# A fused attention and top-p expert kernel: woT's product inside step 0, router columns scaled on ScalarE, second routing part reordered, GpSimd's gathers ahead of its wait

### What does this kernel compute?

```python
# layer 1: gated linear attention, b=2, T=1024, D=256, H=8, chunks of 128
x = L0_attn_x
h = layernorm(x)
q = h @ Wq; k = h @ Wk * scaling
gk = log_sigmoid(h @ Wkg1 @ Wkg2 + bkg2) / 16
v = h @ Wv; g = h @ Wg + bg
# per head and chunk: S_t = exp(gk_t) * S_{t-1} + k_t^T v_t;  o_t = q_t S_t
o = chunked_gla(q, k, v, gk)
o = (o - mean(o)) / sqrt(var(o) + 1e-5)          # per head
x = x + (silu(g) * o) @ Wo
# layer 2: top-p mixture of 8 experts, I=512
h = layernorm(x)
probs = softmax(h @ router_w.T)
w = probs kept in falling order until their sum exceeds 0.9 (with the first that exceeds)
for e in range(8):
    out += (silu(h @ gate_w[e].T) * (h @ up_w[e].T)) @ down_w[e].T * w[:, e:e+1]
x = x + out
```

### What was edited?

woT (Wo turned by TensorE) is copied by ScalarE within step 0, its product with the router columns is computed behind step 0's projection of k, into pX, and ScalarE copies the result into wo; before, the product stood between steps 0 and 1, in pZ, and VectorE copied it. ScalarE makes std by an Exp (before: VectorE's reciprocal) and scales the router columns of x behind each step's out_scale (before: VectorE, ahead of gate_out). In the second routing part VectorE computes probabilities, ranks and kept weights before it normalises the last chunk and splits slots into place and tile, and TensorE counts kept tokens (count_kept(1)) before the last first_hidden. GpSimd's block 1 stands outside the loop in the old order; from block 2 on the gather is issued before the wait for the last scatter.

```diff
--- before.py
+++ after.py
@@ -181,7 +181,7 @@
         pTurn = pX[:].rearrange("p (k b i) -> p k b i", k=KD, b=NB)
         pUpdate = pZ[:, 272:272 + NB * 2 * DV].rearrange("p (b c) -> p b c", b=NB)
         pV = (pVY, pZ); pYStep = (pVY, pX); pYLastStep = (pQK, pGate)
-        pMean = pVY[:, 0:E]; pWoT = pO[:].rearrange("p (k n) -> p k n", k=KD); pWoRw = pZ[:, 400:400 + KD * E].rearrange("p (k c) -> p k c", k=KD)
+        pMean = pVY[:, 0:E]; pWoT = pO[:].rearrange("p (k n) -> p k n", k=KD); pWoRw = pX[:, 0:KD * E].rearrange("p (k c) -> p k c", k=KD)
 
         def count(value):
             return isinstance(value, int) and value <= 0
@@ -371,18 +371,25 @@
             gather(2)
             scatter(0)
             gather(3)
+            e.wait_ge(S["scattered"], 32)
+            e.sem_inc(S["scatter_turn"], 1)
+            gather(1 + AHEAD)
+            scatter(1)
             e.wait_ge(S["starts_d"], 1)
             last_block = e.value_load(starts[0:1, E + 1:E + 2], min_val=MINB * E - 1, max_val=MAXB * E - 1)
-            with e.Fori(1, last_block) as b:
+            with e.Fori(2, last_block) as b:
+                gather(b + AHEAD)
                 e.wait_ge(S["scattered"], 32 * b)
                 e.sem_inc(S["scatter_turn"], 1)
-                gather(b + AHEAD)
                 scatter(b)
             for u in range(2):
                 e.wait_ge(S["last_y_d"], u + 1)
                 e.indirect_dma_start(out=sums[:, :], out_offset=bass.IndirectOffsetOnAxis(ap=idx_last[:, u:u + 1], axis=0),
                                      in_=ybuf_last[:, u * D:(u + 1) * D], in_offset=None, compute_op=ALU.add,
                                      bounds_check=TOK - 1, oob_is_err=False).then_inc(S["scattered"], 16)
+
+        def std_part(m):
+            return [p for p, c in enumerate(stat_parts) if c.start <= m < c.stop][0]
 
         @block.scalar
         def _(e):
@@ -409,6 +416,7 @@
                 e.activation(log_var[:, :, chunks], mean_var[:, :, chunks, 1], ACT.Ln, bias=eps_col[:]).then_inc(S["log_var_d"], 1)
                 e.wait_ge(S["log_var_d"], part + 1)
                 e.activation(rstd[:, :, chunks], log_var[:, :, chunks], ACT.Exp, scale=-0.5).then_inc(S["rstd_d"], 1)
+                e.activation(std[:, :, chunks], log_var[:, :, chunks], ACT.Exp, scale=0.5).then_inc(S["std_d"], 1)
             e.wait_ge(S["eps_c"], 1)
             input_scale(0, stat_parts[0])
 
@@ -508,6 +516,12 @@
                         e.wait_ge(S["update_ps"], n + 1)
                     e.activation(v[:, 0, :], pV[0][:, 0:D], ACT.Copy)
                     e.activation(v[:, 1, :], pV[1][:, 0:D], ACT.Copy).then_inc(S["v_d"], 1)
+
+                def logits_from_x():
+                    e.wait_ge(S["v_ps"], nxt + 1)
+                    e.wait_ge(S["std_d"], std_part(nxt) + 1)
+                    for b in range(NB):
+                        e.activation(logits[:, NB * nxt + b, :], pV[b][:, D:DX], ACT.Copy, scale=std[:, b, nxt:nxt + 1]).then_inc(S["lg_x_d"], 1)
 
                 def out_scale():
                     e.wait_ge(S["var_ps"], n + 1)
@@ -543,7 +557,10 @@
                     input_scale(2, stat_parts[2])
                 if attend:
                     gate_logs()
-                else:
+                if attend and count(n):
+                    e.wait_ge(S["wo_rw_steps"], 1)
+                    e.activation(woT[:], pWoT, ACT.Copy).then_inc(S["wo_rw_steps"], 1)
+                if not attend:
                     weight_hi(wkg_hi, wkg, "wkg_d")
                     weight_hi(wg_hi, wg, "w_g")
                 decay_logs()
@@ -555,6 +572,9 @@
                     row_scale(prv)
                 if attend:
                     gate_sigmoid()
+                if attend and count(n):
+                    e.wait_ge(S["wo_rw_steps"], 3)
+                    e.activation(wo[:, :, D:DX], pWoRw, ACT.Copy).then_inc(S["wo_rw_steps"], 1)
                 decays()
                 if route:
                     route_exp(0)
@@ -569,9 +589,8 @@
                 take_v()
                 if attend:
                     out_scale()
+                logits_from_x()
             act_step(-1, False, True, False, scale=(1, stat_parts[1]))
-            e.wait_ge(S["wo_rw_steps"], 1)
-            e.activation(woT[:], pWoT, ACT.Copy).then_inc(S["wo_rw_steps"], 1)
             act_step(0, True, True, False)
             input_scale(3, stat_parts[3])
             act_step(1, True, True, True)
@@ -798,13 +817,6 @@
                 for b in range(NB):
                     e.tensor_scalar(x2n_of(i)[:, b, :], x2_of(i)[:, b, :], own(negmean2, i)[:, b:b + 1], own(rstd2, i)[:, b:b + 1], ALU.add, ALU.mult).then_inc(S["x2n_d"], 1)
 
-            def logits_from_x(m):
-                e.wait_ge(S["v_d"], m + 1)
-                e.wait_ge(S["std_d"], std_part(m) + 1)
-                for b in range(NB):
-                    e.tensor_scalar(logits[:, NB * m + b, :], pV[b][:, D:DX], std[:, b, m:m + 1], None, ALU.mult).then_inc(S["lg_x_d"], 1)
-
-
             def logits_from_out(i, y):
                 e.wait_ge(S["lg_x_d"], NB * i + NB)
                 for b in range(NB):
@@ -817,15 +829,6 @@
                 c = slice(NB * i, NB * i + NB)
                 e.tensor_tensor(logits[:, c, :], logits[:, c, :], own(rstd2, i)[:].unsqueeze(2).broadcast_to([P, NB, E]), ALU.mult).then_inc(S["lg_d"], 1)
 
-
-            def std_part(m):
-                return [p for p, c in enumerate(stat_parts) if c.start <= m < c.stop][0]
-
-
-            def input_std(part):
-                c = stat_parts[part]
-                e.wait_ge(S["rstd_d"], part + 1)
-                e.reciprocal(std[:, :, c], rstd[:, :, c]).then_inc(S["std_d"], 1)
 
             def weight_lo(dst, src, hi, nth):
                 e.wait_ge(S["weight_hi_d"], nth)
@@ -1055,7 +1058,6 @@
                     block_weights(0, 0, True)
                     e.wait_ge(S["xhi_d"], 1)
                     e.tensor_tensor(flat_of(xnT_lo), pEarlyX[:], flat_of(xnT_hi).bitcast(F32), ALU.subtract).then_inc(S["xlo_d"], 1)
-                    normalise2(n)
                     return
                 if attend and count(n):
                     split_x()
@@ -1101,12 +1103,8 @@
                     early_keep()
                     route_compare(0, ALU.is_equal)
                     route_compare(0, ALU.is_gt)
-                logits_from_x(nxt)
                 if attend:
                     gate_out()
-                if attend and count(n):
-                    e.wait_ge(S["wo_rw_steps"], 3)
-                    e.tensor_copy(wo[:, :, D:DX], pWoRw).then_inc(S["wo_rw_steps"], 1)
             normalise_chunk(0, 0)
             normalise_chunk(1, 0)
             e.wait_ge(S["wkg_ps"], 1)
@@ -1121,17 +1119,12 @@
             weight_lo(wq_lo, wq, wq_hi, 1)
             weight_lo(wk_lo, wk, wk_hi, 2)
             e.wait_ge(S["w_b"], 32)
-            input_std(0)
             vec_step(-1, False, True, False, look=stat_parts[1])
-            input_std(1)
             weight_lo(wg_lo, wg, wg_hi, 4)
             e.wait_ge(S["x_rest"], 16 * NB)
             input_stats(stat_parts[2])
-            input_std(2)
             vec_step(0, True, True, False, ahead=True, last_look=stat_parts[3])
-            input_std(3)
             vec_step(1, True, True, True, ahead=True, last_look=stat_parts[4])
-            input_std(4)
             vec_step(2, True, True, True, ahead=True, splits=((0, 0, 0),))
             vec_step(3, True, True, True, ahead=True, splits=((0, 0, 1), (0, 0, 2)))
             vec_step(4, True, True, True, ahead=True, splits=((1, 1, 0), (1, 1, 1)))
@@ -1140,17 +1133,18 @@
             e.wait_ge(S["moe_const"], 14)
             vec_step(NCH - 1, True, False, True)
             route_slots(0)
-            route_places(0)
             route_probs(1)
             route_compare(1, ALU.is_equal)
             route_compare(1, ALU.is_gt)
             route_rank(1)
             route_keep(1)
-            vec_x(1)
-            early_weights(1)
+            normalise2(NCH - 1)
+            route_places(0)
             route_slots(1)
             e.tensor_scalar(tiles_i[:], pSlot[:, :, NT], float(B - 1), None, ALU.add).then_inc(S["slot_d"], 1)
             route_places(1)
+            vec_x(1)
+            early_weights(1)
             e.wait_ge(S["slot_parts_d"], 4)
             mark_tiles(0)
             mark_tokens(0)
@@ -1432,8 +1426,6 @@
                     e.wait_ge(S["k_end_d"], n + 1)
                     e.wait_ge(S["v_d"], n + 1)
                     e.wait_ge(S["lg_x_d"], two(n))
-                    if not count(n) and count(n - 1):
-                        e.wait_ge(S["wo_rw_steps"], 4)
                     for b in range(NB):
                         for g in range(H // 2):
                             last = e.matmul(pUpdate[32 * g:32 * (g + 1), b, :], k_end[:, b, 32 * g:32 * (g + 1)],
@@ -1502,6 +1494,8 @@
                     e.wait_ge(S["out_sq_d"], n + 1)
                     if not project:
```

(14 more changed lines are left out.)

### Where does the old version spend its time?

The page is one execution under the profiler, slowest core; times in us unless marked ns, Lnnn a source line. Parts: engine busy times, 40 slices in busy tenths (PEclk is TensorE's granted clock), DMA queues, the critical chain, the costliest instruction groups (busy, mean ns, idle before and its releaser), DMA issues.

```text
span 401.7 us, 8956 instructions
## 1 busy us (share of the span) xinstructions
PE 370.0 (92%) x3148; PEld 332.1 (83%) x3149; DVE 277.7 (69%) x649; ACT 202.9 (50%) x437; POOL 149.9 (37%) x140
## 2 busy tenths in 40 slices
PE   6998999999998989869998999999999999999980
PEld 6766777777775779769998998999999999999980
DVE  4794998999899779746756747845684774575430
ACT  3763676976864452235535435444644634643340
POOL 4000000000005212646555555555655555555553
PEclk9996999999999999989999999999999999999996
DMA  6900102140150141222373372373146255233332
GB/s 178 372 20 2 52 28 78 53 147 11 58 204 6 53 109 34 42 54 45 56 211 58 52 215 48 53 212 53 28 99 177 49 141 135 47 57 55 54 62 30
DMA packets 31278, 34.52 MB, mean 86 GB/s; under 512 B 7302, under 2 KB 25424, under 8 KB 31248
## 3 DMA queue, kind: packets, MB, share of 16 engines
q0 software_dynamic: 9792, 13.12, 19.0%
q1 hardware_dynamic: 19472, 19.93, 14.8%
q10 hardware_dynamic: 1984, 1.08, 0.9%
HBM read 23.06 MB, written 11.80 MB: 87 GB/s over the span
## 4 chain that ended last, share of the span: by engine, by line
PE 43%; DVE 14%; issue 13%; DMA 13%; ACT 8%; POOL 5%; DVEq 1%; POOLq 1%; ACTq 0%
DMA out_dram<-ybuf,idx_s 7%; DMA xg<-token_rows,idx_g 6%; PE pS L1317 3%; POOL out_dram L367 3%; PE pS L1318 3%; PE pS L1319 3%; PE pVY L1353 3%; PE pVY L1266 3%; PE pVY L1355 2%; PE pQG L1317 2%; PE pVY L1354 2%; PE pQG L1318 2%; PE pQG L1319 2%; PE pX L1266 2%; DVE masked L891 2%
## 5 line engine op out<-in xcount | busy, mean ns | idle before, releaser
L347 POOL DMA_INDIRECT xg<-token_rows,idx_g x54 | 56.0, 1037 | 104.3 <-issue 82.1
L367 POOL DMA_INDIRECT out_dram<-ybuf,idx_s x48 | 80.5, 1678 | 20.4 <-issue 15.0
L603 ACT ACTIVATE hhi<-masked 128x512 fp32r<-128x512 f32 x49 | 30.8, 629 | 59.2 <-DVE masked L891 57.7
L1317 PE MATMUL pS<-xhi,whi 128*128 128x256 f32 x192 | 56.5, 294 | 3.8 <-DVE xlo L871 3.4
L1353 PE MATMUL pVY<-whi,hhi 128*128 128x256 f32 x192 | 57.2, 298 | 2.5 <-ACT ybuf L613 2.5
L1355 PE MATMUL pVY<-whi,hlo 128*128 128x256 f32 x192 | 54.6, 284 | 0.0
L1354 PE MATMUL pVY<-wlo,hhi 128*128 128x256 f32 x192 | 54.5, 284 | 0.0
L1319 PE MATMUL pS<-xhi,wlo 128*128 128x256 f32 x192 | 54.1, 282 | 0.0
L1318 PE MATMUL pS<-xlo,whi 128*128 128x256 f32 x192 | 54.1, 282 | 0.0
L1317 PE MATMUL pQG<-xhi,whi 128*128 128x256 f32 x188 | 53.0, 282 | 0.0
L1318 PE MATMUL pQG<-xlo,whi 128*128 128x256 f32 x188 | 52.9, 282 | 0.0
(11 more groups left out here) (325 smaller groups left out, 917.9 us busy)
## 6 DMA issues: line engine op xcount, KB each, us to landing
raw<-in_L_ffn_gate_w_dram SPq DMA_DIRECT2D x8, 512.0 KB, 3.5
raw<-in_L_ffn_up_w_dram SPq DMA_DIRECT2D x8, 512.0 KB, 4.9
raw<-in_L_ffn_down_w_dram SPq DMA_DIRECT2D x8, 512.0 KB, 6.7
out_dram<-x SPq DMA_DIRECT2D x7, 256.0 KB, 2.1
token_rows<-x2n SPq DMA_DIRECT2D x7, 256.0 KB, 2.2
xs<-in_L_attn_x_dram SPq DMA_DIRECT2D x2, 768.0 KB, 6.4
token_rows<-zrow SPq DMA_DIRECT2D x7, 132.0 KB, 7.0
xg<-token_rows,idx_g POOLq DMA_INDIRECT x54, 2.8
```

What stands on the lines that cost most here:

```text
L347: e.indirect_dma_start(out=xg[:, u, :], out_offset=None, in_=rows[:, :], in_offset=bass.IndirectOffsetOnAxis(ap=idx_g[:, u:u + 1], axis=0) ...
L367: e.indirect_dma_start(out=sums[:, :], out_offset=bass.IndirectOffsetOnAxis(ap=idx_s[:, u:u + 1], axis=0), in_=ybuf[:, u * D:(u + 1) * D], ...
L603: e.activation(hhi[h][:], hid[h][:], ACT.Copy).then_inc(S[f"hhi_d{h}"], 1)
L1317: e.matmul(out_c, whi[q][:, w], x_hi[:, x], start=(k == 0), stop=False)
```

### How fast was the old version?

| what | value |
|---|---|
| median of 3 runs | 403.79 us (403.63 to 408.35) |
| profiled execution: its own time, its span | 403.45 us, 401.7 us |
| TensorE (PE) busy | 370.0 us, 92% |
| VectorE (DVE) busy | 277.7 us, 69% |
| ScalarE (ACT) busy | 202.9 us, 50% |
| GpSimd (POOL) busy | 149.9 us, 37% |
| chain of waits by engine | PE 43%, DVE 14%, issue 13%, DMA 13%, ACT 8%, POOL 5% |
| gathers (L347) | 54, 1037 ns each |
| scatters (L367) | 48, 1678 ns each |
| first scatter of a loop iteration starts | 206.95 us, 19 iterations on 388.09 us |
| first matmul group of an expert block into pS | from 144.26 us |

### Did it help?

The kernel now needs 2.7% less time.

The changed kernel took 394.69 us (median of 4 runs, 394.52 to 394.75) beside 405.23 us (403.63 to 408.35) for the kernel before in the same comparison: a ratio of 0.973, 95% interval 0.966 to 0.980, so 2.0% to 3.4% faster. The profiled execution took 394.72 us, its span is 393.0 us.

A forecast was written before the change was run, and what follows sets the result against it. The prediction took TensorE behind VectorE at steps 0 and 1, and GpSimd's scatter-landing-gather circle in the loop, to bound the kernel: 403.8 - 4.8 (attention) - 5.8 (loop) = 393.2 us, range 388.8 to 398.2.

The forecast's parts named there:

- attention: Steps 0 and 1 mainly, also 1 and 6: earlier start, full clock and VectorE relief, about 4.8 us less in sum.
- GpSimd's loop: Expert-stage loop: gathers issued during the scatters' landing let TensorE set the pace; 4.8 us, perhaps 1 more in blocks 2 and 3.
- woT's product: Border of steps 0 and 1: product moved into step 0; 2.9 us earlier start, 1.6 clock, less 0.5 for longer step 0.
- The clock's share: Chunk 0's matmuls with wo, slow because the granted clock sank from 30 to 40 us: 1.6 us to gain.
- The router columns: Steps 1 and 6, where VectorE itself ends late: about 0.8 us more; other steps stay as they are.
- the loop's new floor: GpSimd's loop: TensorE's 72 matmuls plus transposes make 9.2 to 9.3 us a block, gaining 0.25 us x 19 = 4.8 us.
- the rival's 9.5: GpSimd's loop: TensorE's floor lies near 9.5 us, so the loop gives nothing: 398 us; chance of within 2% 0.23.
- The second routing part: Reordered routing before the expert loop: worth within 0.5 us, since early TensorE work covers it.
- The feared way to slower: GpSimd's loop: late index list delays turns and scatters, say 0.5 us a block, ending near 409 us; chance of slower 0.03.

### Why was the prediction right, and where it was off?

The forecast was 393.2 us, 388.8 to 398.2: from 403.8 us, 4.8 less for attention and 5.8 less for GpSimd's loop. It measured 394.69 us beside 405.23 us (ratio 0.973, 0.966 to 0.980).

**The main cause** is two moves of about equal size: woT's product no longer stands between steps 0 and 1, where TensorE waited for VectorE ahead of it, and GpSimd's gathers are issued while its scatters land and no longer behind their landing. With only woT's product moved into step 0 the kernel before took 400.21 us instead of 404.6, 4.4 us less. With only GpSimd's loop put back the changed kernel took 399.28 us instead of 394.69, 4.6 us more. The rest is near the noise: the router columns and std on ScalarE are worth 0.8 us by the start of the first gather (130.98 us without, 130.22 with them), and the new order of the second routing part gives no difference (394.77 us with it put back).

**woT's product.** The forecast said that the product left a place where TensorE stood behind VectorE, that chunk 0's matmuls with wo would start earlier and at full clock, and that a longer step 0 would cost little: 4.0 us net. That held: 4.4 us with this move alone. Chunk 0's product with wo started 2.6 us earlier with this move alone, where 2.9 less 0.5 had been forecast, and its four matmuls that took 2.06 us take 1.16. The clock's share was put at 1.6 us; with five dummy products in the pause and nothing else changed the granted clock stayed at 1.00 where it had been 0.51, and the time fell by 1.7 us (ratio 0.995, 0.992 to 0.999, so 0.5 to 3.4 us). That share is the least certain part, since the one trace with the dummy products had a low stretch of its own before them (0.53 from 21.0 to 24.5 us).

**The router columns.** The sum, 0.8 us, was right, but the place was not. The forecast put it at steps 1 and 6, where VectorE ends late. It arose in step 0: VectorE's split of x starts at 17.99 us instead of 19.82, since the router columns and two reciprocals, of which one waited 0.6 us for ScalarE, no longer stand ahead of it.

**GpSimd's loop.** The mechanism held. Two scatters, their landing and two gathers made a circle of 9.53 us a block, and TensorE stood behind it: with the old order, leaving out 8 of 72 matmuls in a block did not make the kernel faster (400.74 us, 399.28 with all), and TensorE was busy for only 164.2 of 183.1 us of the loop, while with the new order the same cut gave 6.7 us. The profile of before names "issue" as what ended 65.0 us of GpSimd's waits ahead of gathers between 200 and 385 us; the landing of the scatters is behind it. The Trainium skill, Perfetto Trace Analysis, DMA Instruction — SWDGE (GPSIMD), says that the profiled end of such an instruction is the end of making descriptors, not of moving the data. The trace agrees: in the kernel before, scatters that show 1.6 us each are followed by mostly 3.1 to 3.5 us in which GpSimd waits for their landing.

**The term that was mis-sized** is what the loop's new floor would give: 4.8 us over 19 blocks, from 9.53 us a block down to a TensorE floor of 9.2 to 9.3. That floor is right for a plain block: in the changed kernel nearly all of them take 9.17 to 9.30 us. But it left out that TensorE builds a list in 5 of the 19 blocks (16 small matmuls, 0.40 us each time). TensorE's busy time over the 19 blocks was 177.7 us in the kernel before, 9.36 us a block, and 178.0 after. It had been idle for only 3.4 of 181.1 us, so in this trace the loop had no more than that to give; it is idle for 0.8 of 178.8 us now. The mean is 9.41 us, about half way between the forecast floor and the rival's 9.5, and the 19 blocks gave 19 x (9.53 - 9.41) = 2.4 us in the two traces. Blocks 1 to 4 gave 1.3 us (1.0 was expected), and 1.1 us was lost again in the last block, where the final scatters now wait for their result instead of standing in GpSimd's queue.

The loop's 2.6 us in these two traces is less than the 4.6 us of the kernel with the loop put back, whose blocks took 9.66 us, not 9.53. A part of that is the clock, which in its trace was at 0.64 from 213.8 to 218.5 us behind a wait of 1.92 us for xlo. Its four runs lie between 397.85 and 400.63 us, so by their spread the loop's share is 3 to 6 us. That the forecast gain of 10.6 us lies so near the measured 10.5 is therefore in part luck: the runs of the kernel before spread from 403.63 to 408.35 us, and the two profiled executions differ by only 8.7 us in their spans.

**The second routing part.** The forecast, at most 0.5 us since early TensorE work covers it, holds for the time, not for the way. By the third pair of gathers it had gained 1.0 us: VectorE's ranks no longer stand behind the normalisation, and the store of the last rows, which started at 144.88 us beside a gather issued at 145.37, now follows both gathers. In the one trace of each, this went into the clock in block 1: behind a wait of 2.21 us TensorE came back 1.0 us earlier than with the old order, but at half its rate, and 12 matmuls later the lead was 0.2 us.

**The feared way to slower**, a late index list that holds up every scatter behind the gather, did not come up. The list did come 1.2 to 1.3 us after GpSimd was ready in most blocks, but the scatters behind it mostly still had 2.0 to 2.7 us to wait for ScalarE.

### What carries over to other kernels?

When one engine issues transfers and also waits for them to land, add up its whole circle (issue, landing, next issue) and compare it with the busiest engine's work for one round; if "issue" ends its waits and it never waits for data, it may set the pace, however low its busy share, 37% here. The test is to leave work out on the busiest engine: here that bought nothing until the order was changed. Put the issue that depends on nothing into the landing time, and take the new pace from the busiest engine's whole busy time over the loop, not from a plain round alone: its idle time there, 3.4 us here, bounds what the loop can give. A short product left between two stages can cost more than its own time, since a pause of TensorE around it can also lower the clock of what follows: 1.03 us of work, 4.4 us of the kernel.

### What did the runs show of the hardware?

- TensorE's granted clock was 0.51 from 33 to 39 us, behind a pause of 1.5 us with sparse work around it (busy for 2.53 of 4 us); with five dummy products (1.28 us) in the pause it was 1.00 there. A pause does not always do this: after a wait of 1.24 us at the same place of step 0 the clock was 1.00 in the kernel before and 0.53 in the one with the dummy products.
- A start that is earlier can be paid back by the clock: behind the wait in block 1 the changed kernel ran from 170.0 to 176.1 us at 0.21 us a matmul, and the one with the old routing order from 171.0 at 0.12 and only from 172.9 to 176.1 us at 0.21. A lead of 1.0 us shrank to 0.2 over 12 matmuls.
- 12 matmuls of the down projection (1.43 us) cover the way from the transposes over ScalarE's xhi and VectorE's xlo almost exactly. With 8 of them TensorE waited for xlo in 19 blocks of 19, 0.6 us on average (11.8 us in all), out of 0.94 us saved in a block.
